# A decoder kernel: the second mixture's combine inside the second attention block, and the first layer's expert weights at fixed places shared with earlier buffers

**Profiler page.** One profiled execution on the slowest core, in us unless ns is written; L12 is line 12 of the kernel. 1 busy time (PEld: TensorE's weight loads), 2 busy tenths in 40 slices (PEclk: granted clock), 3 DMA queues, 4 the chain that ended last, 5 costly groups with the idle time before them and its releaser, 6 DMA issues. The chain is left out here.

```text
span 1477.5 us, 27790 instructions
## 1 busy us (share of the span) xinstructions
PE 1240.8 (84%) x10137; PEld 988.3 (67%) x10138; DVE 801.8 (54%) x1694; ACT 531.9 (36%) x1034; POOL 482.5 (33%) x554
## 2 busy tenths in 40 slices
PE   4769989987399999658999990799999969999990
PEld 3535555554399999628999990577777744569980
DVE  4588888862533333264333326466778845225547
ACT  1456777544222222152222220344444422104440
POOL 2354445523234333115443321021223220017761
PEclk9979999998599999868999995899999989999995
DMA  6100000003711111231311113000000025002325
GB/s 211 29 1 2 2 2 2 2 1 147 279 47 47 45 50 46 79 113 51 119 50 46 46 32 121 15 9 8 16 8 9 1 88 191 0 22 86 92 75 174
DMA packets 47108, 87.34 MB, mean 59 GB/s; under 512 B 7385, under 2 KB 30706, under 8 KB 45746
## 3 DMA queue, kind: packets, MB, share of 16 engines
q1 hardware_dynamic: 33746, 50.90, 9.9%
q0 software_dynamic: 11408, 31.74, 6.9%
q10 hardware_dynamic: 1872, 3.57, 0.7%
HBM read 62.47 MB, written 23.72 MB: 58 GB/s over the span
## 5 line engine op out<-in xcount | busy, mean ns | idle before, releaser
L2009 PE MATMUL psum<-ROWS_T,PLACE_G 128*128 128x128 f32 x3120 | 373.9, 278 | 2.5 <-DVE PLACE_G L1925 2.5
L2009 PEld LDWEIGHTS psum<-ROWS_T,PLACE_G 128*128 128x128 f32 x3120 | 364.0, 195 | 3.6 <-ACT ROWS_T L1872 1.7
L1822 POOL DMA_INDIRECT results<-YS,SIDX x117 | 122.3, 1046 | 273.4 <-ACT YS L1897 261.8
L1935 DVE TENSOR_TENSOR HH<-psum,SLT 128x512 f32<-128x512 f32 x78 | 54.0, 692 | 255.4 <-PE psum L2009 255.4
L2021 PE MATMUL psum<-WB,HH 128*128 x780 | 187.5, 380 | 0.1
L1725 POOL DMA_INDIRECT XS<-rows,IDX x117 | 117.7, 1006 | 194.4 <-DVE IDX L1451 129.2
L2021 PEld LDWEIGHTS psum<-WB,HH 128*128 128x128 f32 x780 | 139.4, 191 | 14.6 <-issue 0.5
L1925 DVE COPY PLACE_G<-WA 128x2048 f32 (+1 forms) x117 | 124.6, 1066 | 34.9 <-issue 33.5
L1897 ACT ACTIVATE YS<-psum 128x256 f32<-128x256 f32 x117 | 44.9, 384 | 263.5 <-PE psum L2021 263.5
L437 DVE TENSOR_REDUCE MX<-psum 128x4 f32<-128x1024 f32 (+1 forms) x96 | 112.8, 1218 | 31.3 <-PE psum L264 22.9
L1884 ACT ACTIVATE SLT<-psum 128x512 f32<-128x512 f32 x78 | 46.6, 597 | 89.3 <-PE psum L2009 89.3
(11 more groups left out here) (360 smaller groups left out, 2160.6 us busy)
## 6 DMA issues: line engine op xcount, KB each, us to landing
WA<-in_wa SPq DMA_DIRECT2D x8, 1024.0 KB, 9.6
PLACE_G<-results SPq DMA_DIRECT2D x16, 512.0 KB, 4.9
CT<-in_ctxT SPq DMA_DIRECT2D x16, 256.0 KB, 2.6
WB<-in_wb SPq DMA_DIRECT2D x8, 512.0 KB, 10.6
rows<-SHARED SPq DMA_DIRECT2D x8, 512.0 KB, 3.3
WA<-in_wa SPq DMA_DIRECT2D x8, 512.0 KB, 7.1
X<-in_x SPq DMA_DIRECT2D x8, 256.0 KB, 12.6
ROOM<-results SPq DMA_DIRECT2D x4, 512.0 KB, 5.9
```

What stands on the lines that cost most here:

```text
L1822: pool.indirect_dma_start(g.y_dram, bass.IndirectOffsetOnAxis(ap=g.SIDX[:, j:j + 1], axis=0), g.YS[:, j % XSLOTS, :], None).then_inc(g.y_s ...
L1935: dve.tensor_tensor(g.HH[:, c % 2, :, :].rearrange("p f t -> p (f t)"), H3[c % 2][:, 0:FH], g.SLT[:, c % 2, :, :].rearrange("p f t -> p (f ...
L2009: last = pe.matmul(bank[:, P * f:P * (f + 1)], g.WCUR[:, c % 2, n, FH * half + P * f:FH * half + P * (f + 1)], g.ROWS_T[:, c % 2, n, :], s ...
```

**Old kernel.**

| what | value |
|---|---|
| time, median of three (lowest to highest) | 1476.81 us (1474.76 to 1477.07) |
| the profiled execution, its own time | 1479.4 us |
| the profiled execution, span of the trace | 1477.5 us |
| PE (TensorE matmul) busy | 1240.8 us, 84% |
| DVE (VectorE) busy | 801.8 us, 54% |
| ACT (ScalarE) busy | 531.9 us, 36% |
| POOL (GpSimd) busy | 482.5 us, 33% |
| attention block 0 ends, first expert tile starts, about | 352 us, 396 us |
| second pass of the experts ends on PE, attention block 1 starts on PE | 888.5 us, 925.8 us |

**Task.**

```python
# layer 0
x = layernorm(x + retention_attention(x))          # quantised projections
x = layernorm(x + softmax_cross_attention(x, ctx)) # 16 heads
x0 = x
for _ in range(2):                                 # the same experts, twice
    z = x * rsqrt(mean(x * x) + 1e-6) * norm_w
    p = softmax(z @ router_w)                      # 8 experts, the best two
    x = x + sum(gate_k * ((silu(z @ w1[e_k]) * (z @ w3[e_k])) @ w2[e_k]) for k in (0, 1))
x = layernorm(x + x0)
# layer 1
x = layernorm(x + causal_softmax_attention(x))
x = layernorm(x + linear_cross_attention(x, ctx))
x = layernorm(x + experts_top2(x) + shared_expert(x))
```

**Change tried.** The second combine and its layernorm are moved out of the expert block into attention block 1. SyncE issues its loads at the start of that block, in five pieces (2, 2, 4, 4 and 4 tiles) into buffers of their own. VectorE runs quarter 0 ahead of its loop and quarters 1, 2 and 3 at the heads of its turns 0, 1 and 2, and TensorE waits for a batch's rows before it transposes them. The other combines use the same pieces.

The weights of layer 0's experts get a fixed region, EXPERTS, and the memory of attention block 0's buffers is laid inside it and inside SHARED_01. Expert weights w1 and w3 of experts 0, 2, 3 and 4 are loaded in attention block 0's last turns. The others are loaded at the start of the first routing block, before the rows are stored; the stores of layer 0's rows are issued by ScalarE instead of SyncE.

In layer 0's routing, `chosen_sums` (three VectorE instructions that need ScalarE's exp) moves from before the lists of tokens to behind them, and the router's weights are prepared after the first two blocks of tokens instead of ahead of them.

```diff
+AHEAD = 0, 2, 3, 4
 # attention_block_0, sync
+            for c in range(KC):
+                R.wait_full(sp, ("sO", NB - 2, c))
+            for e in AHEAD:
+                sp.dma_start(g.EXPERTS[:, e * 2 * EXPERT // 3:(e + 1) * 2 * EXPERT // 3], dram["wa_0"][e]).then_inc(g.w_loaded, 16)
 # route_tokens, sync
             def load(e):
-                sp.dma_start(g.WA[:, e, :, :]..., dram[f"wa_{layer}"][e]).then_inc(g.w_loaded, 16)
+                if layer == 1 or e not in AHEAD:
+                    sp.dma_start(g.WA[:, e, :, :]..., dram[f"wa_{layer}"][e]).then_inc(g.w_loaded, 16)
                 sp.dma_start(g.WB[:, e, :, :]..., dram[f"wb_{layer}"][e]).then_inc(g.w_loaded, 16)
+            if layer == 1:
+                for b in range(BLOCKS):
+                    store_rows(sp, X, b)
             if first_load:
-                for e in range(E // 2):
+                for e in range(E):
                     load(e)
-
             if turn:
-                token_loads(sp, g, 0, True)
-            rows = g.rows_dram.rearrange("(t p) d -> p t d", p=P)
-            for b in range(BLOCKS):
-                if layer == 0:
-                    sp.wait_ge(g.zn_ready, (k - 1) * BLOCKS + b + 1)
-                src = g.ZN if layer == 0 else X
-                sp.dma_start(rows[:, BT * b:BT * (b + 1), :], src[:, BT * b:BT * (b + 1), :]).then_inc(g.rows_stored, 16)
-            if first_load:
-                for e in range(E // 2, E):
-                    load(e)
+                token_loads(sp, g, 0)
 # route_tokens, scalar
                     last.then_inc(g.zn_ready, 1)
+                    act.wait_ge(g.zn_ready, (k - 1) * BLOCKS + b + 1)
+                    store_rows(act, g.ZN, b)
 # route_tokens, vector
             top_two(dve, step)
-            chosen_sums(dve, step)
             if layer == 1:
+                chosen_sums(dve, step)
                 gates(dve, step)
...
             if layer == 0:
                 make_lists(dve, step)
+                chosen_sums(dve, step)
                 gates(dve, step)
 # the combine
+PIECES = ((0, 2), (2, 4), (4, 8), (8, 12), (12, 16))
+def quarter_statistics(dve, g, step, r, q):
+    X, own, tiles = g.X, range(QT * q, QT * (q + 1)), slice(QT * q, QT * (q + 1))
+    token_sums(dve, g, step, r, q)
+    dve.wait_ge(g.g_used, r * QUARTERS + q + 1)
+    for t in own:
+        last = dve.bn_stats(g.TST[:, t, :], X[:, t, :])
+    step(last)
+    for t in own:
+        last = dve.bn_aggr(g.TMV[:, t, :], g.TST[:, t, :])
+    step(last)
+    dve.tensor_scalar(g.TVE[:, tiles], g.TMV[:, tiles, 1], LN_EPS, None, ALU.add).then_inc(g.fvar_ready, 1)
+def quarter_normalised(dve, g, layer, q):
+    X = g.X
+    dve.wait_ge(g.frstd_ready, layer * QUARTERS + q + 1)
+    for t in range(QT * q, QT * (q + 1)):
+        ins = dve.tensor_scalar(X[:, t, :], X[:, t, :], g.TMV[:, t, 0:1], g.TRSTD[:, t:t + 1], ALU.subtract, ALU.mult)
+        if t % 2:
+            ins.then_inc(g.final_ready, 1)
 # expert_tiles, vector, scalar, sync: the combine now for layer 1 alone
-            if last_turn:
+            if layer == 1:
 # attention_block_1, sync
+            token_loads(sp, g, 1)
 # attention_block_1, gpsimd
+            for q in range(QUARTERS):
+                quarter_root(pool, g, 0, q)
 # attention_block_1, vector
+            def combined(q):
+                def step(ins):
+                    chain(ins)
+                    chain.wait()
+                quarter_statistics(dve, g, step, 1, q)
+                quarter_normalised(dve, g, 0, q)
+            dve.wait_ge(g.residual_ready, 2 * QUARTERS)
+            combined(0)
             for turn in range(NB + 5):
                 b0, b1, b2, b3, b4, b5 = stages(turn, 6)
+                if turn < QUARTERS - 1:
+                    combined(turn + 1)
                 if b1 is not None:
                     maxima(dve, g, b1, 1, 1)
 # attention_block_1, tensor
                 if b0 is not None:
+                    pe.wait_ge(g.final_ready, b0 + 1)
                     transposed(pe, g, ("XT", b0), tiles(b0), g.IDENT)
```

More of the change, by code:

```diff
@@ L1212, in moe_layer @@
         g.FH, g.FC = FH, FH // P
-        g.WA, g.WB = ab("WA", [P, E, KC, 2 * FH]), ab("WB", [P, E, FH // P, D])
+        if layer == 0:
+            room = Room(g.EXPERTS)
+            g.WA, g.WB = room("WA", [P, E, KC, 2 * FH]), room("WB", [P, E, FH // P, D])
+        else:
+            g.WA, g.WB = ab("WA", [P, E, KC, 2 * FH]), ab("WB", [P, E, FH // P, D])
         g.RW, g.RWN, g.ROW, g.XS = ab("RW", [P, KC, E]), ab("RWN", [P, KC, ROWS]), ab("ROW", [P, E]), ab("XS", [P, XSLOTS, D])
@@ L1216, in moe_layer @@
         g.ROWN, g.TILEN, g.TOKEN = ab("ROWN", [P, P, NT], F16), ab("TILEN", [P, TILES, NT], F16), ab("TOKEN", [P, NT], F16)
-        g.GATE = [ab(f"GATE{n}", [P, NT]) for n in range(2)]
-        g.TST, g.TMV, g.TVE, g.TRSTD = ab("TST", [P, NT, 6]), ab("TMV", [P, NT, 2]), ab("TVE", [P, NT]), ab("TRSTD", [P, NT])
+        if layer == 1:
+            g.GATE = [ab(f"GATE{n}", [P, NT]) for n in range(2)]
+        token_statistics(g, ab)
         g.IDX, g.SIDX, g.EXP = ab("IDX", [P, TILES], I32), ab("SIDX", [P, TILES], I32), ab("EXP", [P, TILES], I32)
@@ L1228, in moe_layer, with token_statistics @@
             with ExitStack() as buffers:
-                tile_buffers(nc, g, buffers)
+                tile_buffers(nc, g, buffers, layer)
                 expert_tiles(nc, g, dram, out, layer, turn)
             g.moe += 1
+def token_statistics(g, ab):
+    g.TST, g.TMV, g.TVE, g.TRSTD = ab("TST", [P, NT, 6]), ab("TMV", [P, NT, 2]), ab("TVE", [P, NT]), ab("TRSTD", [P, NT])
 def route_buffers(nc, g, scope, layer, turn):
@@ L1241, in route_buffers @@
         g.SQUARES = room[:].rearrange("p (t d) -> p t d", t=NT)
-        g.G = room[:].rearrange("p (k n t d) -> p k n t d", k=2, n=2, t=QT)
-        later = g.NORMED.rearrange("p (k n t) d -> p k n t d", k=2, n=2)
-        g.places = [g.G[:, q, :, :, :] for q in range(2)] + [later[:, q, :, :, :] for q in range(2)]
+        g.places = quarter_places(room[:]) + quarter_places(g.NORMED.rearrange("p t d -> p (t d)"))
     g.TMAX, g.LOGIT, g.SCORE = ab("TMAX", [P, NT]), ab("LOGIT", [P, NT, E]), ab("SCORE", [P, NT, E])
@@ L1265, in route_buffers, with quarter_places, tile_buffers @@
         g.B2, g.CWT = ab("B2", [E + 1, D]), ab("CWT", [E + 1, NT * P])
-def tile_buffers(nc, g, scope):
+def quarter_places(room):
+    room = room.rearrange("p (k n t d) -> p k n t d", k=2, n=2, t=QT)
+    return [room[:, k, :, :, :] for k in range(2)]
+def tile_buffers(nc, g, scope, layer):
     def ab(name, shape, dt=F32):
@@ L1275, in tile_buffers @@
     g.BT, g.WCUR = ab("BT", [P, 2, 2 * g.FC]), place[:, 0:2 * KC * 2 * g.FH].rearrange("p (k c n) -> p k c n", k=2, c=KC)
-    g.G = place[:].rearrange("p (k n t d) -> p k n t d", k=2, n=2, t=QT)
-    g.places = [g.G[:, q % 2, :, :, :] for q in range(QUARTERS)]
+    if layer == 1:
+        g.places = quarter_places(place[:]) + quarter_places(ab("PLACE_H", [P, 4 * QT * D])[:])
 ROUTE_CONST = E * E + E + P + 2 * TILES + NT
@@ L1354, in token_logits, with store_rows @@
         R.filled(last, ("lt",))
+    def store_rows(eng, src, b):
+        rows = g.rows_dram.rearrange("(t p) d -> p t d", p=P)
+        eng.dma_start(rows[:, BT * b:BT * (b + 1), :], src[:, BT * b:BT * (b + 1), :]).then_inc(g.rows_stored, 16)
     def copy_transposed(eng, b, c):
@@ L1568, in load @@
             def load(e):
-                sp.dma_start(g.WA[:, e, :, :].rearrange("p c n -> p (c n)"), dram[f"wa_{layer}"][e]).then_inc(g.w_loaded, 16)
+                if layer == 1 or e not in AHEAD:
+                    sp.dma_start(g.WA[:, e, :, :].rearrange("p c n -> p (c n)"), dram[f"wa_{layer}"][e]).then_inc(g.w_loaded, 16)
                 sp.dma_start(g.WB[:, e, :, :].rearrange("p c n -> p (c n)"), dram[f"wb_{layer}"][e]).then_inc(g.w_loaded, 16)
+            if layer == 1:
+                for b in range(BLOCKS):
+                    store_rows(sp, X, b)
             if first_load:
-                for e in range(E // 2):
+                for e in range(E):
                     load(e)
             if turn:
-                token_loads(sp, g, 0, True)
-            rows = g.rows_dram.rearrange("(t p) d -> p t d", p=P)
-            for b in range(BLOCKS):
-                if layer == 0:
-                    sp.wait_ge(g.zn_ready, (k - 1) * BLOCKS + b + 1)
-                src = g.ZN if layer == 0 else X
-                sp.dma_start(rows[:, BT * b:BT * (b + 1), :], src[:, BT * b:BT * (b + 1), :]).then_inc(g.rows_stored, 16)
-            if first_load:
-                for e in range(E // 2, E):
-                    load(e)
+                token_loads(sp, g, 0)
             sp.wait_ge(g.rows_stored, k * BLOCKS * 16)
@@ L1650, in mean_squares, with router_weights @@
                 dve.tensor_scalar(g.SQ[:, tiles], g.SQ[:, tiles], RMS_EPS, None, ALU.add).then_inc(g.squares_ready, 1)
-            if first_load:
-                step(dve.memset(g.RWN[:], 0.0))
```

(117 more changed lines are left out.)

2 lines of the change are left out of this document (removed).

**Outcome.** New time over old: 0.9956, so close to no change.

The changed kernel took 1470.83 us (median of nine, 1465.05 to 1473.62) beside 1475.84 us before (nine, 1472.62 to 1479.39): a ratio of 0.9956, 95% interval 0.9944 to 0.9968. That is 5 us faster, where 26 were forecast.

A forecast was written before the change was run, and what follows sets the result against it. Where the change acts, TensorE was taken to stand idle behind other engines at the seams between blocks, not to be the limit. Gains of 15 + 7 + 3 + 1.5 = 26.5 us gave 1450 us, between 1439 and 1462.

The forecast's parts named there:

- TensorE starts the second attention block 21 us earlier: Second attention block's start: with two normalised tiles of quarter 0, TensorE starts near 904.5 instead of 925.83, 21 us earlier.
- 2 more come from clearing the buffer VS while the loads fly: Second attention block's start: ScalarE's copy no longer waits for VectorE's clearing of VS; 2 us more, 23 in all.
- Quarter 1 fits in: Second attention block: VectorE does quarter 1, about 8 us, before it has maxima to take.
- half of quarters 2 and 3, 8 us, is given back: Second attention block: about half of quarters 2 and 3's 16 us is absorbed, 8 charged; net gain 15 us.
- the reasoning by busy share: Second attention block: VectorE was busy 11.5 of 20 us, so about half of quarters 2 and 3's 16 us is absorbed.
- The first routing gives 7 us: First expert tile: the 10.4 us wait for weights ends, then the token list and gathers bind, sooner; 7 us gained.
- The second routing gives 3 us: Second routing: TensorE's 13.3 us wait for the first combined quarter shrinks by smaller piece and later chosen_sums; 3 us.
- the last combine 1.5: Last combine: it starts 1.5 us sooner.
- The other way it could go: Quarters 1 to 3 stall TensorE 24 us, half clock costs some 10, early weights delay block 0's end; about 1481 us.
- The chances: Whole kernel: faster 0.94, within 0.2% 0.03, slower 0.03.

**Why the prediction was wrong.**

The forecast was 1450 us, between 1439 and 1462, from a sum of 26.5 us; 1470.83 was measured beside 1475.84 before, 5 us.

The main cause of the outcome: the second combine, moved into the second attention block, gained 20 us where it began (TensorE idle 17.4 instead of 37.4 us), and lost them again in the block's first turns, in two waits of TensorE, 7.1 us behind VectorE's quarter 2 and 12.6 us behind GpSimd's masks. With the combine put back in its old place alone the kernel took 1467.60 us, beside 1467.57 for the changed one. What gain is left needs the four early loads of expert weights: without them alone the kernel took 1477.80 us beside 1476.24 for the one before.

Point by point:

- *TensorE starts the second attention block 21 us earlier, and 2 more come from clearing the buffer VS while the loads fly.* Right: 20.0 and 1.7.
- *Quarter 1 fits in, and half of quarters 2 and 3, 8 us, is given back.* Quarter 1 did fit in. The 8 us are the step that failed: over the whole stage 21.2 us were given back, 19.7 in the two waits and 1.5 in TensorE's busy time (257.3 to 258.8 us for the same matmuls). With 21.2 in place of 8 the sum is 13.3 us and the time 1463.5 (from 1476.8), outside the range. Two errors stand in it. The first is the reasoning by busy share: VectorE was busy 11.5 of 20 us, but its idle time lay in pieces of at most 3.3 us, in which it waited for TensorE's next bank, and an 8 us quarter at the head of a turn delays the maxima for which TensorE waits next (7.1 us behind quarter 2). The second is that only VectorE's queue was looked at. GpSimd, which computes the root of each quarter's layernorm, runs in order too, and the diff puts all four roots ahead of its first mask, so the masks of batch 0 waited for quarter 3, which VectorE reached one turn later. With that root alone moved behind those masks the 12.6 us wait became 3.7, and the kernel took 1462.24 us, 5.3 less than the changed one. With the quarters then moved behind the maxima and their split, the 7.1 us wait went, 5.8 us came back at the next maxima and 2.4 behind quarter 3, and the kernel took 1459.38 us. The Trainium skill (PSUM — Partial Sum Buffer, Engine vs sequencer instructions) calls the queues of ScalarE, VectorE and GpSimd strict FIFO; this trace agrees, with GpSimd idle for 27.4 us, until 944.0 us, in front of one root, while ScalarE had written weights of batch 0 by 930.2 us.
- *The first routing gives 7 us: the wait for weights ends, then the list of tokens and the gathers bind.* Right in size, 8.2, and that the weights no longer end last. But it was not the list that bound: it was ready 2.0 us before the first gather started, which waited until the last store of the rows to be gathered had landed, 10.9 us after the store's issue.
- *The second routing gives 3 us by the smaller first piece and the later sums of the gates, and the last combine 1.5.* Mis-sized. The second routing gave 1.3 us (52.86 to 51.54) and the last combine nothing (39.0 us from TensorE's last product to the end before, 39.7 after). A first piece of half the size did land sooner, after 3.5 us, but quarter 0 needs both its pieces, and VectorE waited for the second one (2.4 us in the last combine, 1.2 in the attention block, 0.5 in the second routing). In the second routing TensorE got quarter 0 1.3 us sooner and then waited 2.0 us more for quarter 1. The list of tokens was ready 2.6 us sooner, but with three more instructions behind it VectorE ended its part of the block 4.0 us after the list instead of 2.8, and in both kernels the first tile started 0.75 us after that end.
- *The other way it could go: 24 us of stalls and some 10 for TensorE's clock, 1481 us in all.* The stalls came near it, 19.7 us; TensorE's busy time rose by 1.5 us only, and in the traces attention block 0 did not end later (345.5 us, before 348.4).
- *The chances* (faster 0.94) held in their direction only; the range was too narrow for a sum whose largest deduction came from a busy share.

The stages of the two traces give 8.2 us in the first routing, 1.3 in the second, 0.5 in the second attention block with the combine, 1.7 in the two passes through layer 0's experts (219.59 to 218.97 and 219.68 to 218.62) and 0.7 less in the last combine, 11 in all, while the medians give 5 in one set and 9 in the other. The slower executions of the changed kernel lie up to 9 us above its traced ones, at a lower mean granted clock (0.927 to 0.933 for those above 1468 us, 0.935 and 0.936 for the traced ones). No trace of them was taken, so where they lose it stays open.

**What to carry to other kernels.**

When work is moved into a pipelined loop, read the queue of every engine that takes part in it, small helpers too: one 1 us instruction that waits for late data, placed ahead of a loop, holds back everything behind it on an in-order engine. Put it behind the instructions that are needed earlier and don't depend on it. Compare the length of the piece with the single gaps of the host engine in the turns where it goes, not with that engine's busy share, and look at what stands right behind it: that is what comes late (here quarters of 7.9 us cost TensorE 7.1 and 3.7 us by VectorE's queue alone). A gain at a block's seam is real only once the end of that block has moved too.

**What the runs showed of the hardware that was not expected.**

The same instructions of attention block 0 took different times from trace to trace: it ended on TensorE at 345.5, 346.1 and 345.7 us in the changed kernel, its repetition and the run with the combine put back, and at 351.0 us in the run with quarter 3's root moved, whose edit acts some 570 us later. The granted clock from 300 us to that end is 0.94 in the changed kernel and 0.90 in the run with the root moved. The kernel before, with its buffers elsewhere and no early loads, ended the block at 348.4 us with 0.92. These 5.5 us are as much as the whole median gain of this change, so spans of single traces can't be compared to a few us; stages with their granted clock can.
